# Softplus as one ScalarE function with two table switches a chunk, and one product in sixteen moved from GpSimd to VectorE

**Trace summary.** The page is one execution under the profiler, slowest core; times in us unless marked ns, Lnnn a source line. Parts: engine busy times, 40 slices in busy tenths (PEclk is TensorE's granted clock), DMA queues, the critical chain, the costliest instruction groups (busy, mean ns, idle before and its releaser), DMA issues.

```text
span 791.4 us, 19538 instructions
## 1 busy us (share of the span) xinstructions
PE 689.2 (87%) x7206; PEld 605.9 (77%) x7206; DVE 742.9 (94%) x801; ACT 592.8 (75%) x1179; POOL 680.3 (86%) x573
## 2 busy tenths in 40 slices
PE   4487889798998979899897989989798998979896
PEld 3276778787887878888787878878787887878784
DVE  5559999999999999999999999999999999999996
ACT  4768687778878777887877788787778778777623
POOL 3249999899989989999998999999898999989992
PEclk8669999999999999999999999999999999999999
DMA  4867577584867758586685858676494966748301
GB/s 110 192 188 211 155 162 228 136 228 135 208 196 160 220 133 219 153 215 190 153 235 125 217 155 208 194 161 212 119 251 138 213 192 157 221 129 223 100 14 40
DMA packets 190034, 136.46 MB, mean 172 GB/s; under 512 B 84914, under 2 KB 169716, under 8 KB 189940
## 3 DMA queue, kind: packets, MB, share of 16 engines
q1 hardware_dynamic: 188978, 134.42, 63.9%
q10 hardware_dynamic: 962, 0.80, 0.4%
HBM read 111.59 MB, written 23.59 MB: 171 GB/s over the span
## 4 chain that ended last, share of the span: by engine, by line
POOL 73%; issue 23%; PE 1%; DVE 1%; DMA 1%; POOLq 1%; ACT 0%; SPq 0%; DVEq 0%; ACTq 0%
POOL states L456 63%; POOL past L424 6%; POOL a_first L439 3%; POOL carry L429 1%; DMA xt<-in_x_t 1%; PE misc L1254 0%; POOLq L423 0%; PE y L1058 0%; DMA out_y<-xs 0%; PE misc L1212 0%; DVE xs L981 0%; POOLq L455 0%; DVE end_stats L971 0%; ACT xs L611 0%; SPq L350 0%
## 5 line engine op out<-in xcount | busy, mean ns | idle before, releaser
L456 POOL TENSOR_TENSOR states<-states,c_all 128x1024 f32<-128x1024 f32 x255 | 603.1, 2367 | 20.6 <-DVE states L796 1.8
L796 DVE TENSOR_TENSOR_SCAN states<-decay,dbx 128x1024 f32<-128x1024 f32 x256 | 582.7, 2278 | 13.7 <-PE dbx L1026 6.3
L489 ACT ACTIVATE decay<-dtt,a_neg 128x508 f32<-128x508 f32 x504 | 327.2, 711 | 1.8 <-DVE states L796 1.8
L1026 PE MATMUL dbx<-b_diag,u_stack 128*128 128x64 bf16 x4096 | 274.1, 247 | 22.9 <-DVE states L796 15.2
L1026 PEld LDWEIGHTS dbx<-b_diag,u_stack 128*128 128x128 bf16 x4096 | 248.5, 122 | 41.0 <-DVE states L796 22.0
L1058 PE MATMUL y<-ident,states 128*128 128x128 f32 x2048 | 269.9, 275 | 7.9 <-ACT xs L611 4.2
L1058 PEld LDWEIGHTS y<-ident,states 128*128 128x128 f32 x2048 | 234.8, 142 | 35.3 <-issue 18.4
L424 POOL TENSOR_TENSOR past<-a_first,states 128x8 f32<-128x8 f32 x192 | 47.6, 248 | 54.1 <-DVE states L796 52.0
L1170 PE MATMUL misc<-w_ffn,e_t 128*128 128x256 f32 x240 | 67.8, 405 | 0.0
L619 ACT ACTIVATE rstd<-stats,eps_col 128x2 f32<-128x2 f32 x60 | 17.5, 292 | 47.1 <-DVE stats L863 47.1
L530 ACT ACTIVATE u_parts<-misc 128x512 bf16<-128x512 f32 x32 | 19.1, 597 | 44.1 <-PE misc L1105 44.1
(11 more groups left out here) (107 smaller groups left out, 579.1 us busy)
## 6 DMA issues: line engine op xcount, KB each, us to landing
c_all<-c_scr SPq DMA_DIRECT2D x128, 512.0 KB, 4.8
u_stack<-u_scr SPq DMA_DIRECT2D x256, 128.0 KB, 3.9
u_scr<-u_parts SPq DMA_DIRECT2D x30, 384.0 KB, 4.0
out_y<-xs SPq DMA_DIRECT2D x31, 256.0 KB, 3.6
xt<-in_x_t SPq DMA_DIRECT2D x14, 512.0 KB, 5.7
b_diag<-b_scr SPq DMA_DIRECT2D x240, 8.0 KB
b_scr<-b_parts SPq DMA_DIRECT2D x16, 128.0 KB, 2.0
u_scr<-u_parts SPq DMA_DIRECT2D x6, 128.0 KB, 2.6
```

The source lines that it names most:

```text
L456: nc.gpsimd.tensor_tensor(h[:], h[:], c_all[:, g // H, ls], ALU.mult).then_inc(S["prod_ok"], 1)
L489: nc.scalar.activation(decay[g][:, :, j, 1:LS], dtt[c.par][:, h, :].rearrange("p (s l) -> p s l", l=LS)[:, :, 1:LS], ACT.Exp, scale=a_neg[ ...
L796: nc.vector.tensor_tensor_scan(out=states[r][:].rearrange("p g l -> p (g l)"), data0=decay[g][:, ls].rearrange("p g l -> p (g l)"), data1= ...
L1026: last = nc.tensor.matmul(dbx[r][:, b, :, k * BL:(k + 1) * BL].rearrange("p g l -> p l g"), u_stack[c.par][:, blk, h * P:(h + 1) * P], b_d ...
```

**Starting point.**

| | before |
|---|---|
| median time | 793.28 us |
| the profiled execution | 793.49 us, span 791.4 us |
| VectorE (DVE) busy | 742.9 us, 94% |
| TensorE (PE) busy | 689.2 us, 87% |
| GpSimd (POOL) busy | 680.3 us, 86% |
| ScalarE (ACT) busy | 592.8 us, 75% |
| DMA | 136.46 MB, mean 172 GB/s |

**Computes.**

```python
proj = x @ x_proj_w.T + x_proj_b                   # 64 + 16 + 16 columns
dt_r, Bm, C = jnp.split(proj, [D_RANK, D_RANK + N], axis=-1)
dt = jax.nn.softplus(dt_r @ dt_proj_w.T + dt_proj_b)
A = -jnp.exp(A_log)
dA = jnp.exp(jnp.einsum('bld,dn->bldn', dt, A))
dBX = (dt * x)[..., None] * Bm[:, :, None, :]
# h[l] = dA[l] * h[l-1] + dBX[l], along the sequence
return jnp.einsum('bldn,bln->bld', h, C)
# then: x = layernorm(x + scan); x = layernorm(x + x @ (ternary(w) * alpha).T + bias)
```

**Patch.** Softplus becomes one activation that writes `dtt` directly, twice a chunk (one for each half). Its function lies in another table, so a table load goes before the first and after the second; ScalarE's decays are dealt over the slots anew, none in slots 3 and 4. The three VectorE steps and three of ScalarE's fall away, as does their buffer traffic. At slot 10 GpSimd makes the past product but not the product with C; VectorE makes that after its scan of slot 11. Some steps of the next chunk move by half a slot or one slot, the second `ut` from slot 8 to 7. In the start-up the work of the first chunk is written out in a new order: the ternary weight is made after the first `ut`, and the first load of C is issued later.

```diff
+SOFTPLUS_SET = 24
+DECAYS = {0: (0,), 1: (1,), 2: (2,), 5: (3,), 6: (4,), 7: (5,), 8: (6, 7), 9: (8,), 10: (9,), 11: (10,), 12: (11,),
+          13: (12,), 14: (13, 14), 15: (15,)}
...
+VECTOR_SLOT = 10
+BY_VECTOR = list(accumulate([0] + [s == VECTOR_SLOT for c, s in PLACES]))
...
+        def products_made(engine, n):
+
+            engine.wait_ge(S["prod_ok"], n - BY_VECTOR[n])
+            if BY_VECTOR[n]:
+                engine.wait_ge(S["vprod_ok"], BY_VECTOR[n])
...
-                    pool.wait_ge(c_in[g // H][ls], c.times(16, 16))
-                    nc.gpsimd.tensor_tensor(h[:], h[:], c_all[:, g // H, ls], ALU.mult).then_inc(S["prod_ok"], 1)
+                    if s != VECTOR_SLOT:
+                        pool.wait_ge(c_in[g // H][ls], c.times(16, 16))
+                        nc.gpsimd.tensor_tensor(h[:], h[:], c_all[:, g // H, ls], ALU.mult).then_inc(S["prod_ok"], 1)
...
-                nc.scalar.activation(e_t[:], half(q), ACT.Abs).then_inc(S["abs_z"], 1)
-                act.wait_ge(S["abs_z"], k + 1)
-                nc.scalar.activation(e_t[:], e_t[:], ACT.Exp, scale=-1.0).then_inc(S["exp_z"], 1)
...
-                nc.scalar.activation(w_t[:], e_t[:], ACT.Identity, bias=1.0).then_inc(S["w_z"], 1)
...
-                nc.scalar.activation(e_t[:], w_t[:], ACT.Ln).then_inc(S["ln_z"], 1)
+            def load_set(number):
+
+                nc.scalar.add_instruction(mybir.InstLoadActFuncSet(
+                    name=nc.get_next_instruction_name(), engine=mybir.EngineType.Activation, act_func_set_id=number,
+                    ins=[], outs=[]))
+
+            def soft_plus(c, q):
+
+                act.wait_ge(S["z_ps"], c.times(2, q + 1))
+                if c.off >= 2:
+                    act.wait_ge(S["aarg_ok"], c.times(2, -4 + q + 1))
+                    act.wait_ge(S["ut_ok"], c.times(2, -4 + q + 1))
+                nc.scalar.activation(dtt[c.par][:, :, q * QL:(q + 1) * QL], half(q), ACT.Softplus).then_inc(S["dtt_ok"], 1)
...
                 if (s, place) == (2, 1):
-                    log_of(c, 0)
+                    b_part2(c)
+                    load_set(SOFTPLUS_SET)
                 if (s, place) == (3, 0):
-                    b_part2(c)
+                    soft_plus(c, 0)
                 if (s, place) == (3, 1):
                     b_part3(c)
                 if (s, place) == (4, 1):
-                    exp_of(c, 1)
-                if (s, place) == (5, 0):
+                    soft_plus(c, 1)
+                    load_set(EXP_LN_SET)
+                if (s, place) == (5, 1):
                     u_part1(c, 0)
-                    one_more(c, 1)
                     first_exps(c, 0)
...
-                nc.vector.scalar_tensor_tensor(half(q), half(q), 0.0, e_t[:], ALU.max, ALU.add).then_inc(S["rp_ok"], 1)
...
-                nc.vector.scalar_tensor_tensor(half(q), w_t[:], 1.0, half(q), ALU.subtract, ALU.subtract,
-                                               reverse1=True).then_inc(S["v_ok"], 1)
...
-                nc.vector.tensor_tensor(dtt[c.par][:, :, q * QL:(q + 1) * QL], half(q), e_t[:], ALU.add).then_inc(S["dtt_ok"], 1)
...
+            def product(i, s):
+
+                c, g, ls = at(i, s)
+                h = states[ring(i, s, 4)]
+                dve.wait_ge(S["scan_ok"], unit(i, s) + 1)
+                dve.wait_ge(S["past_ok"], INNER[unit(i, s + 2) + 1])
+                dve.wait_ge(c_in[g // H][ls], c.times(16, 16))
+                nc.vector.tensor_tensor(h[:], h[:], c_all[:, g // H, ls], ALU.mult).then_inc(S["vprod_ok"], 1)
+
             def slot(i, s):
                 scan(i, s)
                 if at(i, s) is not None and walk(i, s, 1) is not None:
                     add_past(*walk(i, s, 1))
+                if s == VECTOR_SLOT + 1:
+                    product(i, s - 1)
```

More of the change, by code:

```diff
@@ L65 @@
 LATE = (1, 3)
+DECAYS = {0: (0,), 1: (1,), 2: (2,), 5: (3,), 6: (4,), 7: (5,), 8: (6, 7), 9: (8,), 10: (9,), 11: (10,), 12: (11,),
+          13: (12,), 14: (13, 14), 15: (15,)}
+FIRST_DECAYS = {0: (0, 1), 1: (2,), 2: (3,), 5: (4, 5), 6: (6, 7), 7: (8,), 8: (9,), 9: (10,), 10: (11,)}
 STATS = {5: (0, 0), 9: (0, 1), 12: (1, 0), 15: (1, 1)}
@@ L160, in selective_scan_ternary_kernel @@
         proj = sb("proj", [PROJ, LC])
-        e_t = sb("e_t", [P, QT, D])
-        w_t = sb("w_t", [P, QT, D])
+        turned = sb("turned", [P, QT, D])
+        end_turned = sb("end_turned", [P, QT, D])
         ut = sb("ut", [P, H, QL])
@@ L179, in selective_scan_ternary_kernel @@
         xs = [sb(f"xs{k}", [P, LT, D]) for k in range(2)]
-        xnt = e_t[:, :, :].rearrange("p t d -> p (t d)").rearrange("p (h l) -> p h l", h=H)
+        xnt = turned[:, :, :].rearrange("p t d -> p (t d)").rearrange("p (h l) -> p h l", h=H)
         stats = sb("stats", [P, LT // QT, QT * 3])
@@ L195, in selective_scan_ternary_kernel @@
             proj_ok b1_ok b2_ok b3_ok
-            abs_z exp_z w_z ln_z rp_ok v_ok dtt_ok ut_ok u1_ok u2_ok u3_ok aarg_ok afirst_ok
+            dtt_ok ut_ok u1_ok u2_ok u3_ok aarg_ok afirst_ok
             decay0_ok scan_ok past_ok first_ok carry_ok dbx_ok prod_ok y_ok y_sum0 y_sum1
             stats_ok lnv_ok rstd_ok shift_ok xn_ok xnt_ok out_ok
-            end_prod end_bn end_st end_ln end_rs end_xn end_tr end_xnt end_ffn end_out""".split()
+            vprod_ok end_prod end_bn end_st end_ln end_rs end_xn end_tr end_xnt end_ffn end_out""".split()
         S = {n: sem(n) for n in names}
@@ L215, in selective_scan_ternary_kernel @@
         end_bank = [misc[0], misc[1], spare]
-        end_xnt_buf = [e_t[:, :, :].rearrange("p t d -> p (t d)").rearrange("p (h l) -> p h l", h=H),
-                       w_t[:, 0, :].rearrange("p (h l) -> p h l", h=H), w_t[:, 1, :].rearrange("p (h l) -> p h l", h=H)]
+        end_xnt_buf = [turned[:, :, :].rearrange("p t d -> p (t d)").rearrange("p (h l) -> p h l", h=H),
+                       end_turned[:, 0, :].rearrange("p (h l) -> p h l", h=H), end_turned[:, 1, :].rearrange("p (h l) -> p h l", h=H)]
         def end_tiles(g):
@@ L252, in c_load @@
                 if last_mult is not None:
-                    sp.wait_ge(S["prod_ok"], last_mult)
+                    products_made(sp, last_mult)
                 src = c_scr[ls, bass.ds(c.times(N, ng * G), G), :].rearrange("g l -> (g l)").partition_broadcast(P)
@@ L363, in _ @@
             b_save(first)
-            c_load(first, 0, 0, None)
+            first_u_save(0, 0)
             first_b()
-            for part in range(PARTS):
-                first_u_save(0, part)
+            first_u_save(0, 1)
+            first_u_save(0, 2)
             first_u_load(0, 0)
             first_u_load(0, 1)
+            c_load(first, 0, 0, None)
             first_u_save(1, 0)
@@ L497, in half @@
                 return misc[q][:, :].rearrange("p (h l) -> p h l", h=H)
[L499 to L505, removed]
-                nc.scalar.activation(e_t[:], half(q), ACT.Abs).then_inc(S["abs_z"], 1)
-                act.wait_ge(S["abs_z"], k + 1)
-                nc.scalar.activation(e_t[:], e_t[:], ACT.Exp, scale=-1.0).then_inc(S["exp_z"], 1)
[L510 to L513, removed]
-                nc.scalar.activation(w_t[:], e_t[:], ACT.Identity, bias=1.0).then_inc(S["w_z"], 1)
-            def log_of(c, q):
-                act.wait_ge(S["w_z"], c.times(2, q + 1))
-                act.wait_ge(S["rp_ok"], c.times(2, q + 1))
-                nc.scalar.activation(e_t[:], w_t[:], ACT.Ln).then_inc(S["ln_z"], 1)
+            def load_set(number):
[8 more added lines that the diff above has]
+                nc.scalar.activation(dtt[c.par][:, :, q * QL:(q + 1) * QL], half(q), ACT.Softplus).then_inc(S["dtt_ok"], 1)
             def u_part1(c, q):
@@ L572, in prep @@
                 if (s, place) == (1, 1):
-                    exp_of(c, 0)
-                if (s, place) == (2, 0):
-                    one_more(c, 0)
                     b_part1(c)
                 if (s, place) == (2, 1):
-                    log_of(c, 0)
+                    b_part2(c)
+                    load_set(SOFTPLUS_SET)
                 if (s, place) == (3, 0):
-                    b_part2(c)
+                    soft_plus(c, 0)
                 if (s, place) == (3, 1):
@@ L583, in prep @@
                 if (s, place) == (4, 1):
-                    exp_of(c, 1)
-                if (s, place) == (5, 0):
+                    soft_plus(c, 1)
+                    load_set(EXP_LN_SET)
+                if (s, place) == (5, 1):
                     u_part1(c, 0)
-                    one_more(c, 1)
                     first_exps(c, 0)
-                if (s, place) == (5, 1):
-                    log_of(c, 1)
-                if (s, place) == (6, 0):
+                if (s, place) == (6, 1):
                     u_part2(c, 0)
-                if (s, place) == (7, 0):
+                if (s, place) == (7, 1):
                     u_part3(c, 0)
@@ L639, in xn_transposed @@
                     act.wait_ge(S["ffn_ps"], c.times(LT, q * QT))
```

(114 more changed lines are left out.)

**Predicted.** VectorE was taken to set the pace, with GpSimd close behind and binding in light slots. 793.3 us less 21 for the chunks and 3 for the start gave about 769 us, range 753 to 785.

**After the run.** The edit saved 4.0% of the run time.

The changed kernel takes 761.59 us, the median of four executions (759.68 to 763.16), against 793.49 us for the kernel before: a ratio of 0.9596, with 0.9563 to 0.963 as the 95% interval. It is 32 us faster; 769 us was forecast, with 753 to 785 as the range.

What follows compares the result with a forecast made beforehand.

Steps and rivals of the forecast that it cites:

- What bounds the kernel: Between start-up and tail: VectorE sets the pace, busy 46.03 us of a 47 us stretch, with GpSimd close behind at 42.60.
- The chunk's gain: In the 15 chunks: each falls by about 1.4 us, 21 us in all, about half of the 39 us if all showed.
- light slots: Slots where VectorE has only scan and add, about 2.4 us: they go at GpSimd's pace, 2.6 us each.
- each group of four slots: Way of counting a chunk: the slower engine is taken in each four slots, giving a fall of about 1.4 us.
- A second step: VectorE's work in a chunk: six steps removed save 3.6 to 4.1 us, one product adds 1.22; net some 2.6 less.
- The product's price: Product moved to VectorE in each chunk: adds 1.22 us there where GpSimd is idle, and takes 2.37 us off GpSimd.
- ScalarE and its tables: Each chunk: ScalarE trades four 0.62 us activations for one, twice, adds two 1.28 us table loads, and has room.
- The start: Start-up: the chain from z to the first step sizes shrinks from some 4 us to under 1; perhaps 3 us saved.

**Why the prediction was right, and which steps missed.**

**The cause of the gain.** The kernel became 32 us faster (793.49 to 761.59) because six softplus steps a chunk were taken off VectorE, the engine that sets the pace. With six useless instructions of the same length put at their places, and ScalarE's new softplus kept, the kernel took 787.65 us; without them 750.64 us. A chunk took 46.07 against 43.41 us. (Both have all 16 products of a chunk, the states times C, on GpSimd; the changed kernel makes one of them on VectorE.) The six are 4.2 us of instructions a chunk; the chunk got 2.7 us shorter without them, because two other steps of VectorE got longer, by 0.8 us a chunk (`ut` from 708 to 868 ns and `shift`, a small step of the norms, from 378 to 502 ns), and because instructions overlap by up to 0.1 us each. In all kernels without added table loads, the chunk is VectorE's busy time plus 0.5 to 1.0 us:

| kernel | VectorE busy a chunk | chunk |
|---|---|---|
| before | 45.3 | 46.2 |
| before, product moved | 46.0 | 46.5 |
| changed | 43.2 | 44.1 |
| changed, product back on GpSimd | 42.4 | 43.4 |
| the same with six useless instructions | 45.2 | 46.1 |
| changed, product made by neither | 42.3 | 43.3 |

(The first column is VectorE's busy share between 130 and 680 us times the chunk, so it says that VectorE is 98 to 99% busy in each; that its work sets the time is shown by the six useless instructions.)

**What bounds the kernel: right.** The prediction put VectorE first, and it was 98% busy in the middle before and after.

**The chunk's gain: right in direction, too small.** It was to fall by 1.4 us, 21 us in all; it fell by 2.1, and the 15 chunks by 28.8 us. The step that failed is the one that let GpSimd set the pace of the light slots at 2.6 us each, and took the slower engine in each group of four slots, so that about half of VectorE's saving would show. Light slots of VectorE, a scan and an add, go by every 2.44 us in both kernels. GpSimd falls behind by 0.16 us in such a slot and catches up in the next heavy one; what counts is each engine's sum over the chunk, and GpSimd's (40.8 us in the changed kernel) was below VectorE's (43.2). With one product in sixteen made by neither engine the chunk took 43.32 us, against 43.41 with all on GpSimd; VectorE still ran a stub of 0.16 us for it, so 2.37 us less on GpSimd were worth at most 0.25 us.

A second step missed the other way. VectorE was to lose 2.6 us of work a chunk; its busy time fell by 2.05 (45.29 to 43.24), mainly as `ut` grew from 832 to 921 ns and `shift` from 300 to 402 ns, some 0.6 us a chunk. All of what VectorE lost showed in the chunk. One error made the forecast gain too small and the other too large, so that 769 us lies near 762 is in part luck.

**The product's price: mis-sized.** It was put down at its 1.22 us on VectorE. Moving it from GpSimd to VectorE costs 0.67 us a chunk in the changed kernel and 0.3 us in the kernel before. In both, its slot grew by 0.96 us (2.43 to 3.39 us), and the other slots gave 0.3 and 0.7 us back. A part of that is `shift`, which waits for GpSimd's products and got shorter with one of them gone (502 to 402 ns, and 300 to 270 ns in the kernel before); the larger part in the kernel before is not explained. It is a loss in both: moving it alone made the kernel before 0.7% slower (799.43 us), and giving it back to GpSimd in the changed kernel brought 750.64 us against 755.51 us for the instructions of the changed kernel on the same chip (the 15 chunks after the first: 651.7 against 661.1 us).

**ScalarE and its tables: right for the change, for a poor reason.** "It has room for that" was read from its busy share. One load of 1.28 us ahead of the copy of `y` fits, with TensorE waiting 0.45 us for the copy; three in a row made TensorE wait 3.03 us and, with some loss of TensorE's clock on top, the chunk 5.0 us longer (830.12 us), although ScalarE was idle for a fifth of the time in the changed kernel.

**The start: half of it.** The shorter chain from z to the step sizes was to bring 3 us. The first scan comes 2.9 us earlier, at 30.4 us; in the five other kernels with the one-function softplus it began at 30.6 to 31.8 us, against 33.3 before. Whether the shorter chain or the new order of the start-up brought this no run separates. The first chunk is another 3.7 us shorter, which was not predicted; it varies with TensorE's clock, by 2.8 us between two executions of the same instructions.

**The tail: not foreseen.** In the profiled execution it was 5.4 us longer, with TensorE's clock at its lower level from about 740 to 756 us; in an execution of the same instructions at full clock it was 6 us shorter than that. Whether the change makes the lower clock likelier stays open: four of six profiled executions with the one-function softplus had a tail of 24 to 25 us, both with the seven steps one of 20 us. The forecast of 769 us is some 7 us off because the chunk term was 8 us too small and the start 4 us too small, while the tail took 5 us back.

**What to carry to other kernels.**

Find the engine that is full in the steady stretch and sum its work over a whole period; a neighbour that is slower in single slots but has the smaller sum didn't set the pace here, and relieving it was not worth a microsecond of the full engine. Take redundant steps off the full engine even where another one pays with table loads, but read that engine's room at the very place, from who waits for the instruction that will stand behind the new one, and not from its busy share. A change made of two parts should be timed in its parts: here one brought more than the whole, and the other took some of it back.

**What the runs showed of the hardware.**

**VectorE's busy time holds waits for GpSimd.** The timeline of the changed kernel, VectorE and GpSimd:

```profile
412.29 2.36 POOL L470 TENSOR_TENSOR states<-states,c_all 128x1024 f32<-128x1024 f32 x1
413.90 0.16 DVE L785 TENSOR_TENSOR dbx<-dbx,past 128x8 f32<-128x8 f32 x1
413.96 0.72 DVE L848 SCALAR_TENSOR_TENSOR shift<-stats,rstd 128x2 f32<-128x2 f32 x1
...
416.86 1.21 DVE L865 TENSOR_TENSOR states<-states,c_all 128x1024 f32<-128x1024 f32 x1
417.01 1.13 POOL L442 TENSOR_TENSOR carry<-a_first,states 128x8 f32<-128x8 f32 x1 [2.18 <-issue]
```

`shift` works on two elements a partition, and takes 135 ns at best; here it shows 0.72 us and ends at 414.68, just after GpSimd's product (414.65). The other way round, GpSimd's `carry`, 0.21 us at other times, shows 1.13 us and ends at 418.14, just after VectorE's product (418.07). Both have two operands in SBUF. Of the 60 `shift` the 29 longest, 515 to 791 ns, end within 0.03 us behind a product of GpSimd. (Instructions of VectorE also overlap: `shift` starts at 413.96 us, the add ahead of it ends at 414.06.) The add of `past` onto `dbx` in PSUM took 0.16 us beside the same GpSimd product, and the scan, with one operand in PSUM, took 2,277 to 2,279 ns in the mean in every kernel. The Trainium skill, on the page "SBUF — State Buffer", section "SBUF: two separate sides", says that a VectorE operation with two SBUF inputs and a GpSimd operation that reads SBUF take one port pair as an exclusive lock for the whole instruction, and the loser waits. By that rule, the trace agrees: the losers end 0.03 and 0.07 us after the winners. With one product moved off GpSimd the mean of `shift` falls, from 300 to 270 ns in the kernel before and from 502 to 402 ns with the new softplus. How full GpSimd is doesn't fix it by itself: at 92% busy in the middle it is 300 ns in the kernel before and 402 ns in the changed one. It depends on which instruction of GpSimd it meets.

**A table load cost its 1,283 ns and little more here.** All 33 have that length. In the changed kernel one starts at 436.94 us, 0.02 us after the activation ahead of it ends, and the activation behind it starts at 438.23 us, 0.01 us after its end; two activations in a row overlap by 0.1 us instead. The Trainium skill, on the page "ScalarE: Activation LUTs", section "What ACT_TABLE_LOAD costs", gives about 1,283 ns, which agrees, and a drain of about 1,380 ns besides, which this trace doesn't show; the measurement decides. Of two equal loads in a row only one was in the trace.

**Softplus as one function took as long as a copy.** 596 ns for 128x512, against 600 ns for the Abs that it replaced and 592 ns for the copy of the same size.
